# Maximum products of attention scores on the two row halves of TensorE

**Trace summary.** The page is one execution under the profiler, slowest core; times in us unless marked ns, Lnnn a source line. Parts: engine busy times, 40 slices in busy tenths (PEclk is TensorE's granted clock), DMA queues, the critical chain, the costliest instruction groups (busy, mean ns, idle before and its releaser), DMA issues. The chain is left out here.

```text
span 1049.9 us, 20937 instructions
## 1 busy us (share of the span) xinstructions
PE 960.6 (91%) x7428; PEld 652.0 (62%) x7428; DVE 613.3 (58%) x1890; ACT 506.7 (48%) x934; POOL 578.4 (55%) x875
## 2 busy tenths in 40 slices
PE   3489999999999999999999838999899999999993
PEld 1366777777777777777776526666556566565562
DVE  4277878787878777777877656898512222122121
ACT  0357676767676676767675437676111211111110
POOL 1545666565656565656564452565704554655645
PEclk9699999999999999999999877999999999999997
DMA  6164443535353535443544002221124354665422
GB/s 200 55 170 126 123 131 107 146 103 135 95 151 101 138 104 137 118 130 97 134 113 129 28 19 84 64 79 42 44 92 105 84 122 109 115 144 117 107 64 22
DMA packets 100830, 109.76 MB, mean 105 GB/s; under 512 B 32488, under 2 KB 87680, under 8 KB 100730
## 3 DMA queue, kind: packets, MB, share of 16 engines
q1 hardware_dynamic: 68576, 99.79, 34.0%
q0 software_dynamic: 30720, 7.92, 5.5%
q10 hardware_dynamic: 1434, 0.75, 0.3%
HBM read 70.60 MB, written 44.71 MB: 110 GB/s over the span
## 5 line engine op out<-in xcount | busy, mean ns | idle before, releaser
L688 DVE TENSOR_REDUCE score_max<-max_ring 100x1 f32<-100x361 f32 x512 | 265.7, 526 | 114.4 <-PE max_ring L1015 114.1
L538 POOL TENSOR_TENSOR q_stacked<-minus_max_T,quarter_rows_bf 32x800 bf16<-32x800 bf16 x64 | 97.1, 1518 | 182.5 <-ACT minus_max_T L879 182.5
L841 ACT ACTIVATE probs<-scores 121x800 f32<-121x800 f32 x189 | 158.0, 836 | 37.1 <-PE scores L1036 35.1
L1015 PE MATMUL max_ring<-k_stacked,q_stacked 96*100 96x361 bf16 x512 | 166.0, 329 | 2.6 <-DVE score_max L688 1.9
L1700 POOL DMA_INDIRECT out<-y,output_row x64 | 126.7, 1980 | 26.4 <-issue 26.4
L1784 ACT ACTIVATE expert_silu<-gate_psum 128x500 f32<-128x500 f32 (+1 forms) x48 | 28.1, 586 | 209.9 <-PE up_psum L1737 209.9
L1814 DVE TENSOR_TENSOR hidden<-expert_silu,up_psum 128x500 f32<-128x500 f32 (+1 forms) x48 | 32.3, 674 | 154.8 <-ACT expert_silu L1784 154.8
L1064 PE MATMUL sum_bank<-probs,v 120*32 120x100 f32 (+1 forms) x3072 | 106.4, 256 | 5.5 <-ACT probs L841 5.2
L1036 PE MATMUL scores<-q_stacked,k_stacked 128*121 128x200 bf16 x756 | 101.4, 257 | 0.0
L1064 PEld LDWEIGHTS sum_bank<-probs,v 120*32 120x32 f32 (+1 forms) x3072 | 63.6, 109 | 58.5 <-ACT probs L841 36.5
L1002 PE MATMUL ring<-wv,ctx_over_std_T 128*120 128x256 f32 (+1 forms) x384 | 97.7, 378 | 0.0
(11 more groups left out here) (205 smaller groups left out, 1704.2 us busy)
## 6 DMA issues: line engine op xcount, KB each, us to landing
k_stacked<-k_rows SPq DMA_DIRECT2D x96, 180.5 KB, 3.4
k_rows<-k_hi_and_lo SPq DMA_DIRECT2D x32, 361.0 KB, 3.0
ctx_raw<-in_ctx SPq DMA_DIRECT2D x32, 360.0 KB
q_stacked<-q_of_pairs_rows SPq DMA_DIRECT2D x96, 100.0 KB, 2.7
expert_rows_weighted<-zeros SPq DMA_DIRECT2D x16, 503.9 KB
rows<-expert_rows_weighted SPq DMA_DIRECT2D x16, 503.9 KB
q_of_pairs_rows<-q_of_pairs SPq DMA_DIRECT2D x32, 200.0 KB, 1.9
expert_gate<-in_w_gate SPq DMA_DIRECT2D x16, 352.0 KB, 5.9
```

Of the source, the lines that this page charges most:

```text
L538: nc.gpsimd.tensor_tensor(qt[b % 4][MAX, slots(k), :, :], mT[MAX, :].unsqueeze(1).to_broadcast([32, HH, LQ]) .rearrange("p (g i) q -> p g ...
L688: nc.vector.reduce_max(mx[b % 2][:, h:h + 1], mring[h % 2][0:LQ, 0:LK], axis=X).then_inc(max_emptied[h % 2], 1)
L841: nc.scalar.activation(probs[u % 2][0:KN[u % KT], :, :].rearrange("p (c h) q -> p c (h q)", c=2), score_banks(b, u)[0:KN[u % KT], :, 0:4 * ...
L1015: nc.tensor.matmul(mring[i][0:LQ, 0:LK], qt[b % 4][ALL, 2 * g + k, i, :], kt[b % 4][ALL, 2 * g + k, :], start=True, stop=True).then_inc(ma ...
```

**Timings so far.**

- time, median of 3 runs: 1054.74 us (1051.41 to 1056.43)
- the profiled execution: 1051.6 us, span 1049.9 us
- TensorE matmul, busy: 960.6 us, 91%
- TensorE weight load, busy: 652.0 us, 62%
- VectorE, busy: 613.3 us, 58%
- GpSimd, busy: 578.4 us, 55%
- ScalarE, busy: 506.7 us, 48%
- maximum products, 512: 166.0 us of TensorE records
- reductions of the maxima, 512: 265.7 us of VectorE

**Reference program.**

```python
q = (Qn @ Wq.T).reshape(B, LQ, H, DH_Q)
k = (Kn @ Wk.T).reshape(B, LK, H, DH_Q)
v = (V @ Wv.T).reshape(B, LK, H, DH_V)
L = jnp.einsum('bqhd,bkhd->bhqk', q, k) / TEMP
L = jnp.clip(L, -10000.0, 10000.0)
A = jax.nn.softmax(L, axis=-1)
O = jnp.einsum('bhqk,bkhd->bqhd', A, v).reshape(B, LQ, DIM_O)
```

**Change tried.** Four pairs of heads lie in each half of the heads. Even and odd pairs now use opposite row halves: for odd pairs the two high blocks of q stand in rows 0 to 63, for even pairs in rows 64 to 127, and the low block of q and the maxima stand in the other half. A maximum product now takes 64 rows, q_high with both parts of k, and leaves the low part of q out of the maximum (the scores still have it). Two such products, of opposite halves, are issued one directly after the other into the two banks. The work of TensorE and VectorE is put in a new order around these eight twos; the value projection's second bank and the second transposed maxima change places in the ring of three PSUM banks. GpSimd writes the rows of the maxima in four operations a batch instead of two, and the stacking takes ten DMA issues a batch instead of six. The diff, without the constants of the setup, the clipping program's part of `score_unit` and counts of semaphores:

```diff
@@ -292,7 +292,7 @@
 
 
     PER = [("zT", 3), ("nT0", 3), ("nT1", 3), ("OT", -1), ("mT1", 0), ("Q", 3), ("K0", 3),
-           ("K1", 3), ("V0", 3), ("V12", 3), ("mT0", 1), ("oT", -1), ("OP", -1)]
+           ("K1", 3), ("V0", 3), ("mT0", 1), ("V12", 3), ("oT", -1), ("OP", -1)]
     NR = 3
...
@@ -420,13 +421,22 @@
 
             return mbanks if b == B - 1 and u % 2 else scores
 
-        HIGH, ALL, MAX = slice(0, 64), slice(0, 96), slice(96, 128)
-
-        def slots(k):
-            return slice(k, HP, 2)
+        def head(n):
+
+            k, j, i, r = n // HH, n % HH // 4, n // 2 % 2, n % 2
+            return HH * k + 4 * j + 2 * r + i
+
+        def rows_high(r):
+            return slice(64 * (1 - r), 64 * (1 - r) + 64)
+
+        def rows_low(r):
+            return slice(64 * r, 64 * r + 32)
+
+        def rows_max(r):
+            return slice(64 * r + 32, 64 * r + 64)
 
         def copies(n):
-            return 16 * 3 * n
+            return 16 * 4 * n
...
@@ -461,20 +471,26 @@
                     sp.wait_ge(q_kept[s], 16 * (b // 2 + 1))
                     if b > 3:
                         sp.wait_ge(scores_done, 6 * (b - 3))
-                    src = q_rows[s].rearrange("(g p) (l c) -> l p g c", g=4, l=2)
-                    for c in range(2):
-                        sp.dma_start(qt[w][32 * c:32 * c + 32, :, :, :].rearrange("p (g k) i q -> p g (k i q)", k=KH),
-                                     src[0]).then_inc(qt_loaded[w], 16)
-                    sp.dma_start(qt[w][64:96, :, :, :].rearrange("p (g k) i q -> p g (k i q)", k=KH),
-                                 src[1]).then_inc(qt_loaded[w], 16)
+                    src = q_rows[s].rearrange("(j r p) (l c) -> l r p j c", j=2, r=2, l=2)
+                    dst = qt[w][:, :, :, :].rearrange("p (j r k) i q -> p r j (k i q)", j=2, r=2)
+                    for r in range(2):
+                        high, low = rows_high(r).start, rows_low(r)
+                        for to in (high, high + 32):
+                            sp.dma_start(dst[to:to + 32, r, :, :], src[0, r]).then_inc(qt_loaded[w], 16)
+                        sp.dma_start(dst[low, r, :, :], src[1, r]).then_inc(qt_loaded[w], 16)
 
                 def stack_k(b):
                     s, w = b % 2, b % 4
                     sp.wait_ge(k_kept[s], 16 * (b // 2 + 1))
                     src = k_rows[s].rearrange("(g p) (l c) -> l p g c", g=4, l=2)
-                    for c in range(3):
-                        sp.dma_start(kt[w][32 * c:32 * c + 32, :, :].rearrange("p (g k) t -> p g (k t)", k=KH),
-                                     src[c % 2]).then_inc(kt_loaded[w], 16)
+                    dst = kt[w][:, :, :].rearrange("p (g k) t -> p g (k t)", k=KH)
+                    for to in (0, 64):
+                        sp.dma_start(dst[to:to + 32, :, :], src[0]).then_inc(kt_loaded[w], 16)
+                    src = k_rows[s].rearrange("(j r p) (l c) -> l r p j c", j=2, r=2, l=2)
+                    dst = kt[w][:, :, :].rearrange("p (j r k) t -> p r j (k t)", j=2, r=2)
+                    for r in range(2):
+                        to = rows_high(r).start + 32
+                        sp.dma_start(dst[to:to + 32, r, :, :], src[1, r]).then_inc(kt_loaded[w], 16)
...
@@ -535,12 +551,15 @@
 
                 def max_rows(b, k):
                     wait_emptied(pool, f"mT{k}", b)
-                    nc.gpsimd.tensor_tensor(
-                        qt[b % 4][MAX, slots(k), :, :], mT[MAX, :].unsqueeze(1).to_broadcast([32, HH, LQ])
-                        .rearrange("p (g i) q -> p g i q", i=2),
-                        m.quarter_b[MAX, :].rearrange("p (g i) -> p g i", i=2).unsqueeze(3)
-                        .to_broadcast([32, 4, 2, LQ]), ALU.mult).then_inc(mrow_done, 1)
-                    pool.wait_ge(mrow_done, 2 * b + k + 1)
+                    for r in range(2):
+                        rows = rows_max(r)
+                        nc.gpsimd.tensor_tensor(
+                            qt[b % 4][rows, :, :, :].rearrange("p (j r k) i q -> p r k j i q", j=2, r=2)[:, r, k, :, :, :],
+                            mT[rows, :].unsqueeze(1).to_broadcast([32, 4, LQ])
+                            .rearrange("p (j i) q -> p j i q", i=2),
+                            m.quarter_b[rows, :].rearrange("p (j i) -> p j i", i=2).unsqueeze(3)
+                            .to_broadcast([32, 2, 2, LQ]), ALU.mult).then_inc(mrow_done, 1)
+                        pool.wait_ge(mrow_done, 4 * b + 2 * k + r + 1)
...
@@ -679,14 +698,23 @@
 
                     half = slice(HH * k, HH * (k + 1))
                     dve.wait_ge(max_clipped, 2 * b + k + 1)
-                    nc.vector.tensor_scalar(mneg[k][:, 96:96 + HH], mxn[b % 2][:, half], -CLIP, None, ALU.max
-                                            ).then_inc(mneg_done, 1)
-
-                def maximum(b, h):
-
-                    dve.wait_ge(max_filled[h % 2], 8 * b + h // 2 + 1)
-                    nc.vector.reduce_max(mx[b % 2][:, h:h + 1], mring[h % 2][0:LQ, 0:LK], axis=X
-                                         ).then_inc(max_emptied[h % 2], 1)
+                    nc.vector.tensor_scalar(
+                        mneg[k][:, :].rearrange("p (r o c) -> p r o c", r=2, o=2)[:, :, 1, 0:4]
+                        .rearrange("p r (j i) -> p r j i", i=2),
+                        mxn[b % 2][:, half].rearrange("p (j r i) -> p r j i", j=2, r=2), -CLIP, None, ALU.max
+                    ).then_inc(mneg_done, 1)
+
+                def maximum(b, n):
+
+                    r, h = n % 2, head(n)
+                    dve.wait_ge(max_filled[r], 8 * b + n // 2 + 1)
+                    nc.vector.reduce_max(mx[b % 2][:, h:h + 1], mring[r][0:LQ, 0:LK], axis=X
+                                         ).then_inc(max_emptied[r], 1)
+
+                def maxima(b, *pairs):
+                    for i in pairs:
+                        maximum(b, 2 * i)
+                        maximum(b, 2 * i + 1)
 
                 def take_sums(b):
...
@@ -739,66 +767,54 @@
                     if p:
                         affine_x(t + 3)
                     if x:
-                        maximum(t + 1, 0)
+                        maxima(t + 1, 0)
                     if s:
                         minus_max(t, 1)
                     if clips:
                         clip(t, 0)
                     if s:
                         spread_max(t, 1)
-                    if x:
-                        maximum(t + 1, 1)
                     if o:
                         divide(t - 1)
                     if x:
...
                         statistics(t + 4, [2, 3])
-                    if x:
-                        maximum(t + 1, 5)
-                    if n:
-                        aggregate(t + 4)
-                    if x:
-                        maximum(t + 1, 6)
                     if p:
                         k_low(t + 3, 0)
                     if clips:
                         clip(t, 2)
                     if x:
-                        maximum(t + 1, 7)
+                        maxima(t + 1, 3)
                         minus_max(t + 1, 0)
+                    if n:
+                        aggregate(t + 4)
+                    if x:
+                        spread_max(t + 1, 0)
+                    if p:
+                        k_low(t + 3, 1)
                     if clips:
                         clip(t, 3)
                     if x:
-                        maximum(t + 1, 8)
-                        spread_max(t + 1, 0)
-                    if p:
-                        k_low(t + 3, 1)
-                    if x:
-                        maximum(t + 1, 9)
-                        maximum(t + 1, 10)
+                        maxima(t + 1, 4)
                     if clips:
                         clip(t, 4)
                     if x:
-                        maximum(t + 1, 11)
-                        maximum(t + 1, 12)
+                        maxima(t + 1, 5, 6)
                     if clips:
                         clip(t, 5)
                     if x:
-                        maximum(t + 1, 13)
-                        maximum(t + 1, 14)
-                        maximum(t + 1, 15)
+                        maxima(t + 1, 7)
 
                 for k in range(KH):
                     last = nc.vector.memset(mneg[k][:, :], 0.0)
...
@@ -943,12 +959,12 @@
                         normalise(t + 4, [1, 2])
                     if s:
                         exps(t, 4)
-                    if p:
-                        take_values(t + 3, [1, 2])
                     if o:
                         take_o_ln(t - 1)
                     if s:
                         exps(t, 5)
+                    if p:
+                        take_values(t + 3, [1, 2])
                     if o:
                         take_projection(t - 1)
...
-                def scores_for_max(b, h, clips):
-                    if h == 0:
```

(138 more changed lines are left out.)

**Estimate beforehand.** TensorE was taken to bound the loop; per step, -1.1 us overlap, up to +1.3 changes of tiling and +0.5 waits gave -0.6 to +0.7, over 32 steps -19 to +22; leaning to +11 us, 1066 us, 8 in 10 between 1036 and 1090.

**After the run.** Slower: a run takes 4.1% more time than it did.

| | before | after |
|---|---|---|
| time, median | 1053.59 us (4 runs) | 1095.70 us (4 runs, 1094.52 to 1097.25) |
| ratio of after to before | | 1.0413 (95% interval 1.0389 to 1.0436) |
| the profiled execution's span | 1049.9 us | 1094.7 us |
| a step of the attention loop, mean of 24 and 25 steps | 17.21 us | 18.41 us |
| first transpose of x to the start of the last sums | 569.0 us | 612.7 us |

The account below looks back on a forecast made before the run.

Parts of the forecast that it names:

- TensorE bounds the loop: In a stretch of the attention loop TensorE is busy 28.20 of 28.40 us, VectorE 21.33.
- The overlap saves 1.1 us a step: Maximum products: 16 a step hold TensorE 2.56 us; eight twos on opposite row halves need about 1.44, gaining about 1.1.
- a two then takes 0.18 us: Maximum products: two on opposite row halves, run at once, hold TensorE about 0.18 us; one alone holds it 0.16.
- A change of tiling costs 0.09 us, 15 of them up to 1.3 us: TensorE around each two: 0.09 us a change, from 0.25 against 0.16 before the sums; some 15 more a step.
- Waits of 0.5 us a step, for VectorE: Twos standing close together: TensorE waits for VectorE to empty both banks, estimated at 0.5 us a step.
- VectorE's second reduction: The second product of the next two waits for two reductions of 526 ns, about 1.4 us after the issue.
- GpSimd's rows in four pieces and the extra DMA issues have slack: Rows of the maxima and stacking: GpSimd's four pieces and the added DMA issues have slack.
- The sum lies between -0.6 and +0.7 us, and I lean to +11 us: Attention loop, a step; over 32 steps -19 to +22 us, leaning to +11; slower 0.55, faster 0.31.
- my own full price: Attention loop: changes of tiling at up to 1.3 us a step make +0.7 us a step, +22 us over 32 steps.
- the changes to hide behind weight loads: Strongest opposite case, at the twos: halves overlap fully and changes of row tiling hide, giving about 1036 us.

**Why the prediction was wrong.**

In what follows a *two* is a pair of maximum products issued one directly after the other, and a group's *slot* is the time from its start on TensorE to the start of the next group. A *change of tiling* is a place in TensorE's queue where the array goes over from one split into row or column parts to another, or to none. *On the whole array* means twos of 96 rows, laid out as in the kernel before.

The change made a step of the attention loop 1.20 us longer (17.21 to 18.41 us). The prediction said 1066 us, in a range of 1036 to 1090; the kernel took 1095.70. There are two causes of near equal size, and runs separate them: the changes of tiling that the row halves bring, and waits that the new order brings.

**Row halves cost more than they return: 20 us.** The whole-array and the row-half version of the same order, with the same exponentials moved forward in both, took 1067.50 and 1087.86 us (steps of 17.48 and 18.21 us). The overlap itself is real: with both products of each two on the same half a two held TensorE for 0.437 us, on opposite halves for 0.286, so eight twos save 1.21 us a step. Against it stand 15 more changes of tiling a step, which so cost 0.72 (the difference of the unrounded means) + 1.21 = 1.93 us, or 0.13 us each. The kernel before, given 64-row maximum products and nothing else, had 23 more changes a step and grew by 2.92 us, 0.127 us each, to 1149.79 us; it agrees. Both averages are on the low side, as longer TensorE work hides waits for other engines. Where nothing waits, a two on one half and its two neighbours take 0.33 us more than on the whole array, 0.16 us for each change.

**The order of the twos brought waits: about 23 us.** On the whole array, with no added change of tiling, the new order took 1091.10 us. There the sums of values waited 35.0 us in all for exponentials that ScalarE's order put behind two normalisations; with the exponentials put first it took 1067.50, still 15.1 us above the kernel before. About half of these 15.1 us lie in the loop's first four steps and at its end and were not taken apart. In the changed kernel the transposes ahead of the waiting sums have a slot of 0.52 us, on the whole array 1.40, which fits that its longer TensorE slots gave ScalarE time; moving the exponentials there brought the slot to 0.32 and won 7.8 us. Of the 1.20 us a step, 0.27 thus go to the order, 0.72 to the halves and 0.20 to the exponentials. These are differences from one kernel to the next, so that they add up by construction; what stands by itself is the price from the cut to 64 rows, by which the halves should cost 15 x 0.127 - 1.21 = 0.70 us. In another order the shares differ: undoing the halves alone wins nothing clear of the noise (1095.70 and 1091.10 us, steps of 18.41 and 18.43), because the wait that they hid comes out.

Step by step:

- *TensorE bounds the loop.* Right: after the change it is busy 28.16 us of a stretch of 28.40.
- *The overlap saves 1.1 us a step.* Right for the overlap itself: 1.21. That a two then takes 0.18 us was wrong: it took 0.29, where two products on the whole array take 0.31.
- *A change of tiling costs 0.09 us, 15 of them up to 1.3 us.* This is the step that failed, a term that was mis-sized: it measured 0.13 us and 1.93 (0.16 each where nothing waits). I read it from the slot of a maximum product ahead of the column-tiled sums (0.25 instead of 0.16), which holds only what the group ahead of a change pays. That much came out: the score products ahead of a two took 0.09 us more. But the group behind a change pays too, and that I did not price: the key projection behind a two took 0.10 us more (1.41 instead of 1.31), and its weights were loaded only as it started.
- *Waits of 0.5 us a step, for VectorE.* The size came out (0.27 + 0.20), in part by luck, since the place was right only in part. I named VectorE's second reduction. The slots show 0.24 and 0.08 us for it in two of the eight twos, and with reductions of half the length the kernel still took 1087.16 us. The wait for ScalarE's exponentials I had not seen.
- *GpSimd's rows in four pieces and the extra DMA issues have slack.* Nothing speaks against it: TensorE's idle time for these rows is 0.5 us in all.
- *The sum lies between -0.6 and +0.7 us, and I lean to +11 us.* The measured terms are -1.21, +1.93 and +0.47, which is +1.19 us a step and 32 us over the 27 full steps; the loop's beginning and end, with 12 us more, I did not take apart. Forecasting +11 us, half of what my own full price gave (+22), was the second error. I left room for the changes to hide behind weight loads; the trace shows the weight load starting together with its matmul on both sides of a two.

The Trainium skill, "TensorEngine Tiling (Array Packing)", section "Key Properties", says that changing the tiling mode, as distinct from the tile, drains TensorE. The trace agrees in that the slots ahead of and behind a two grow by 0.09 and 0.10 us; a drain as such it does not show. The section "Theoretical Speedup" of the same page of the Trainium skill allows a factor of up to two for a small dimension of 64 or less; of the streams alone the trace shows that (0.151 us saved of two streams), of the slot of a two only 0.31 to 0.29 us.

**What to carry to other kernels.**

Count changes of tiling along TensorE's queue, and price each from both sides: the group ahead of it and the group behind it. Here a pair of short matmuls that saves one stream of 361 columns (0.15 us) does not pay for two changes of 0.13 to 0.16 us each; more tiled matmuls in a row between the two changes would have to share their price (not tried here). When an edit lengthens the bounding engine's work, look for waits that this hides before judging it by undoing it: here the undone version was as slow, for a reason of its own that one move in ScalarE's order took away.

**What the runs showed of the hardware.**

- A bf16 matmul of 64 rows, alone between whole-array matmuls, had a slot of 0.28 us; one of 96 rows and the same 361 columns had 0.16. Fewer rows cost more time. It is the change of tiling that costs, not the 64 rows: a second product on the same half added 0.15 us (0.437 for two), no more than one of 96 rows.
- A second matmul on the opposite row half came free: 0.286 us for two, 0.283 for one.
- Across a change of tiling the weight load started with its matmul (317.05 and 317.05 us, the weight queue idle for 0.17 us before it); without one it started 0.16 us ahead (302.03 and 302.19 us). In the middle of the loop every key projection behind a two does the same: 0.002 us ahead on the halves, 0.15 us on the whole array.
